# Masked cross-attention: probabilities of four heads side by side, streamed through each chunk of context rows

### What does this kernel compute?

```python
q = xn @ Wq * scale
kv = media @ Wkv
k, v = jnp.split(kv, 2, axis=-1)
q, k, v = (to_heads(q), to_heads(k), to_heads(v))
sim = jnp.einsum('bhid,bhjd->bhij', q, k)
sim = jnp.where(media_mask[:, None, None, :], sim, neg_inf)
sim = sim - jax.lax.stop_gradient(jnp.max(sim, axis=-1, keepdims=True))
attn = jax.nn.softmax(sim, axis=-1)
out = jnp.einsum('bhij,bhjd->bhid', attn, v)
...
return out @ Wout
```

### Which lines change?

The buffer of transposed probabilities, which held one head in each of two buffers, now holds four heads in each of two buffers, with the four heads of one chunk side by side. TensorE does the product once for every four heads: for each chunk, the context rows are loaded once and 400 columns are streamed, in place of 100 columns for each head. The product is done in the step of the fourth head. The semaphore `pv_done` now counts groups of four heads, and the waits on it are set to match.

```diff
-        probsT = [sb(f"probsT{i}", [D, 12, S]) for i in range(2)]
+        probsT = [sb(f"probsT{i}", [D, 12, 4, S]) for i in range(2)]
...
-                    sync.wait_ge(pv_done, (n - UN + 1) * H)
+                    sync.wait_ge(pv_done, (n - UN + 1) * 2)
...
                 u = t.back(4)
-                if u.exists(plan.items):
+                if u.phase(4) == 3 and u.exists(plan.items):
                     k, h, slot4 = u.index(), u.phase(H), u.phase(PER) // H
-                    if h % 4 == 0:
-                        at_least(pe, o_read, u.index(4) - plan.out_banks + 1)
-                    for g, cuts in enumerate(plan.groups):
-                        at_least(pe, pT_read, k * len(plan.groups) + g + 1)
-                        for j, (lo, size) in enumerate(cuts):
-                            c = 4 * g + j
-                            i = pe.matmul(out_bank(plan, h // 4)[:, (h % 4) * S:(h % 4 + 1) * S],
-                                          rows_in[slot4][0:size, c, :], probsT[u.phase(2)][0:size, c, :],
-                                          start=(c == 0), stop=(c == len(plan.cuts) - 1))
+                    at_least(pe, o_read, u.index(4) - plan.out_banks + 1)
+                    at_least(pe, pT_read, (k + 1) * len(plan.groups))
+                    for c, (lo, size) in enumerate(plan.cuts):
+                        i = pe.matmul(out_bank(plan, h // 4)[:, 0:4 * S], rows_in[slot4][0:size, c, :],
+                                      probsT[h // 4][0:size, c, :, :].rearrange("p h q -> p (h q)"),
+                                      start=(c == 0), stop=(c == len(plan.cuts) - 1))
                     i.then_inc(pv_done, 1)
...
                     k = u.index()
-                    at_least(act, pv_done, k - 1)
+                    h = u.phase(H)
+                    if h % 4 == 0:
+                        at_least(act, pv_done, u.index(4) - 1)
...
-                        act.activation(probsT[u.phase(2)][0:plan.part, 4 * g:4 * g + n_full, :],
+                        act.activation(probsT[h // 4][0:plan.part, 4 * g:4 * g + n_full, h % 4, :],
...
-                    at_least(dve, pv_done, k + 1)
+                    at_least(dve, pv_done, u.index(4) + 1)
```

More of the change, by code:

```diff
@@ L783, in step @@
                         if n_full < len(cuts):
-                            act.activation(probsT[u.phase(2)][0:plan.tail, 4 * g + n_full, :],
+                            act.activation(probsT[h // 4][0:plan.tail, 4 * g + n_full, h % 4, :],
                                            pT_bank[slot][0:plan.tail, n_full * S:(n_full + 1) * S], ACT.Copy)
-                        act.activation(probsT[u.phase(2)][0:plan.part, 4 * g:4 * g + n_full, :],
+                        act.activation(probsT[h // 4][0:plan.part, 4 * g:4 * g + n_full, h % 4, :],
                                        pT_bank[slot][0:plan.part, 0:n_full * S].rearrange("p (c q) -> p c q", c=n_full),
```

### Where does the old version spend its time?

How to read it: one execution, slowest core, us unless ns; L and a number is a source line. 1 busy time by engine, 2 the same in 40 slices (tenths; PEclk the granted TensorE clock), 3 DMA queues, 4 the chain that set the end, 5 groups by cost and what they waited for, 6 DMA issues and landing times. The chain is left out here.

```text
span 1792.4 us, 38602 instructions
## 1 busy us (share of the span) xinstructions
PE 1509.9 (84%) x10982; PEld 1214.2 (68%) x10983; DVE 1117.7 (62%) x3447; ACT 824.9 (46%) x2266; POOL 468.8 (26%) x585
## 2 busy tenths in 40 slices
PE   0899999699999998998409839999997999998553
PEld 0688787578888887887306628888875777776312
DVE  4688888545555553555604466666665666665876
ACT  0455555255655654665204425555552444443053
POOL 1555555110000002554362413333320000000022
PEclk9999999889999998999559959999998999999555
DMA  2000000010000000000511110000003222220001
GB/s 55 1 1 0 0 0 0 25 30 13 19 13 12 13 1 10 10 8 3 205 46 42 42 44 1 0 0 0 0 1 106 84 83 83 83 83 18 12 1 37
DMA packets 38281, 52.97 MB, mean 30 GB/s; under 512 B 10909, under 2 KB 28453, under 8 KB 37917
## 3 DMA queue, kind: packets, MB, share of 16 engines
q1 hardware_dynamic: 32834, 45.51, 8.2%
q0 software_dynamic: 3456, 5.20, 1.0%
q10 hardware_dynamic: 1882, 0.98, 0.2%
HBM read 44.16 MB, written 7.50 MB: 29 GB/s over the span
## 5 line engine op out<-in xcount | busy, mean ns | idle before, releaser
L470 POOL TENSOR_TENSOR a_kblk<-a_qk,all_headmask 128x1600 f32<-128x1600 f32 x64 | 183.2, 2863 | 197.6 <-ACT a_qk L326 195.1
L348 ACT ACTIVATE a_probs<-a_probs 100x400 f32<-100x400 f32 x256 | 137.5, 537 | 185.6 <-DVE a_probs L423 185.6
L282 PE MATMUL a_outp<-a_vone,a_probsT 128*100 128x100 f32 x2048 | 222.7, 252 | 0.0
L260 PE MATMUL a_scores<-a_kblk,a_qk 128*100 128x400 f32 x512 | 217.1, 506 | 2.8 <-POOL a_kblk L470 2.7
L420 DVE TENSOR_REDUCE a_top<-a_scores 100x4 f32<-100x400 f32 x256 | 145.8, 569 | 95.8 <-PE a_scores L260 90.8
L282 PEld LDWEIGHTS a_outp<-a_vone,a_probsT 128*100 128x100 f32 x2048 | 200.7, 168 | 0.1
L268 PEld LDWEIGHTS a_pT<-all_ident,a_probs 100*100 100x100 f32 x1024 | 109.5, 127 | 95.3 <-issue 94.6
L815 DVE CUSTOM_DVE_ANT_0 xa_probs<-xa_psum,xa_mask_add 100x420 f32<-100x420 f32 x128 | 76.2, 596 | 142.9 <-PE xa_psum L716 134.4
L423 DVE TENSOR_TENSOR a_probs<-a_scores,a_top 100x400 f32<-100x400 f32 x256 | 147.2, 575 | 26.1
L342 ACT ACTIVATE a_probsT<-a_pT 100x400 f32<-100x400 f32 x256 | 128.4, 502 | 65.4 <-PE a_pT L268 63.1
L740 PE MATMUL xa_psum<-xa_probsT,xa_rows 105*128 105x100 f32 x1024 | 135.1, 275 | 0.0
(11 more groups left out here) (393 smaller groups left out, 3219.7 us busy)
## 6 DMA issues: line engine op xcount, KB each, us to landing
cp_rows<-in_ctx SPq DMA_DIRECT2D x32, 704.0 KB
xa_rows<-in_ctx SPq DMA_DIRECT2D x16, 210.0 KB
routed<-er_spare_rows SPq DMA_DIRECT2D x1, 2064.0 KB, 7.6
ex_xin<-routed SPq DMA_DIRECT2D x8, 258.0 KB
ex_w<-in_L_ffn_W SPq DMA_DIRECT2D x2, 1024.0 KB
ex_b1row<-in_L_ffn_b SPq DMA_DIRECT2D x1, 2048.0 KB
ex_back<-answers SPq DMA_DIRECT2D x4, 400.0 KB
xb_rows<-in_ctx SPq DMA_DIRECT2D x16, 52.5 KB
```

Of the source, the lines that this page charges most:

```text
L260: pe.matmul(scores[t.phase(2)][0:S, 0:HG * S], qk[slot][:, 0, :], kblk[slot][:, HG * g:HG * g + HG, :], start=rotary, stop=True).then_inc( ...
L282: ins = pe.matmul(outp[slot][0:S, half * ROW:(half + 1) * ROW], probsT[u.phase(2)][:, h, :], vone[slot][:, hh, :], start=(hh % HALF == 0), ...
L348: act.activation(p, p, ACT.Exp, scale=SCALE).then_inc(exp_done, 1)
L470: pool.tensor_tensor(kblk[slot][:, :, :], q[:, 1:2, :].broadcast_to([D, H, S]), st.headmask[:, :].rearrange("p (h a) -> p h a", a=1).broad ...
```

### What were the times without the change?

| what | value |
|---|---|
| median of three runs | 1794.85 us |
| span of the profiled execution | 1792.4 us |
| TensorE matmul busy | 1509.9 us (84%) |
| TensorE weight load busy | 1214.2 us (68%) |
| VectorE busy | 1117.7 us (62%) |
| ScalarE busy | 824.9 us (46%) |
| GpSimd busy | 468.8 us (26%) |

### Faster or slower?

The kernel needs nearly the same time, 0.28% more.

The changed kernel takes 1799.12 us (median of 7 runs, 1797.59 to 1800.55) against 1794.73 us of the kernel before (7 runs): an estimated ratio of 1.0028, 95% interval 1.0018 to 1.0039 (all ratios here are estimated from the runs of both kernels, so they are not exactly the quotients of the medians). It is slower by a little over 4 us, where 27 us less were forecast.

The account below looks back on a forecast made before the run. The prediction took TensorE to bound the first pass, with other engines setting part of the pace in the second. It summed 1795 - 30 + 5 - 2 = 1768 us, with a range of 1759 to 1783 us.

Parts of the forecast that it names:

- TensorE sets the pace of the first pass, so what it saves there reaches the end: First pass: TensorE never idle, 305.4 us busy of 305.4, 2.39 us an item, so its gain should reach the end.
- Eight passes of 400 columns in place of thirty-two of 100 save 0.93 us a group, 30 us: First pass product: four heads cost 3.6 us now, 2.67 us grouped; 0.93 us times 32 groups gives 30 us.
- the 0.83 ns a column of the scores: First pass: scores, two passes of 420 columns in 0.70 us, gave the rate used for the 400-column passes.
- put down to the weight load: First pass: a short pass takes 0.112 us against 0.083 us for its 100 columns; weight load was given the rest.
- The block costs stalls of 0.15 us a group in the first pass, 5 us: First pass: the long product delays the next scores; lags hide most, leaving 0.15 us a group, 5 us.
- the forecast's 1.42 us: First pass: ScalarE's work an item, 181.7/128, set against 1.07 us of TensorE work in steps without product.
- The second pass gains 2 us: Second pass: four heads 0.88 us against 0.67 us, at most 7 us; other engines partly set the pace, so 2 us.
- The strongest way to a slower kernel: First pass: starved ScalarE and VectorE, refill 1.3 us a group, loss 0.4 us, 1807 us; slower by over 0.2%: chance 0.04.
- The sum: Whole kernel: 1795 - 30 (passes) + 5 (first-pass stalls) - 2 (second pass) = 1768 us.

Follow-up runs that it names:

- the grouping alone: Changed kernel with the product still in the step of the fourth head, but in passes of 100 columns, head after head: 1843.69 us, ratio 1.0268 to the kernel before.

### Why was the prediction wrong?

The main cause of the measured outcome: doing the product once for four heads puts it in one block of TensorE, and TensorE works its list in order, so the next scores, and with them VectorE, ScalarE and GpSimd, stand behind it. With the four heads grouped but the passes left at 100 columns the kernel took 1843.69 us, 49 us more than before, with the same matmuls in it; at full clock a sequence took 0.79 us more in the first pass and 1.65 us more in the second. (In its profiled execution, which took 1855.37 us, about 10 us were a lower granted clock of TensorE in the second pass.) The saving of the long passes in the first pass is real, 26 us. Waits at the block there took back 11 us of it, and the second pass, which lost 16.2 us, took more than the rest.

- *TensorE sets the pace of the first pass, so what it saves there reaches the end.* Right. With the long passes in the first pass alone, spread over four steps, and the output projection two steps later, a sequence there went from 19.71 to 18.09 us and the kernel took 1771.82 us.
- *Eight passes of 400 columns in place of thirty-two of 100 save 0.93 us a group, 30 us.* Nearly: 0.84 us a group by the length of the block, and 26 us by the time of a sequence (19.71 to 18.09 us) with the same passes spread over four steps. A block of eight took 2.76 us and not 2.67 us: 0.345 us a pass, 0.86 ns a column, where the forecast took the 0.83 ns a column of the scores. Why the short passes cost 0.112 us was put down to the weight load. By the Trainium skill, TensorE: Matmul & The Clock Gate, section LDWEIGHTS, a load takes its number of columns over 1.2 ns, an estimate of 0.107 us for the 128 columns of context here; the distance of 0.112 us between short passes agrees with it, and so do the transposes, with 105 columns loaded: 0.0875 us by the same estimate, 0.092 us apart in the trace, with 100 columns streamed in both. The load records themselves are longer, a mean of 0.192 us for the 128 columns of context, and overlap each other.
- *The block costs stalls of 0.15 us a group in the first pass, 5 us.* The mechanism was right and the size wrong. A sequence took 18.76 us with the block and 18.09 us with the same passes spread: 0.67 us a sequence, 0.33 us a group, 11 us in all. The steps without product hold 1.07 us of TensorE's work, and ScalarE has a mean of 1.47 us an item to do (the forecast's 1.42 us divided a window of some 124 items by 128). In the trace of the changed kernel TensorE waits ahead of each block, some 0.2 us at one and 0.5 us at the other of each sequence, and the wait that its profile names there is for ScalarE's copy of transposed probabilities.
- *The second pass gains 2 us.* This is the step that failed, with the wrong sign: it lost 16.2 us. The forecast compared the passes (0.88 us for four heads one by one, 0.67 us for four at once) and saw that other engines set part of the pace, but it did not ask in which steps. Counted from the scores of one head to those of the next, a sequence has eight steps. Three of them got shorter when their product of 0.22 to 0.31 us left them, by 0.6 us together. Three did not: two had lasted 0.80 and 0.82 us, in which the next maximum, exponential, reciprocal and division have to come round (they took 0.82 and 0.88 us without a product, so it had been free there), and one went from 0.49 to 0.74 us. The block of four heads, 0.74 us, stood just ahead of the second projection of the next sequence and just ahead of the output projection. These two steps grew by 0.73 and 0.69 us; 0.45 us of each is the longer product, and the rest is longer waits ahead of it. Moving that product two steps later and nothing else took the kernel from 1799.12 to 1784.07 us, and a sequence of the second pass from 10.65 to 9.38 us; putting the second pass back to one head a step gave 1783.56 us and 9.43 us. So even in the better place the longer passes did not earn the forecast's 2 us.
- *The strongest way to a slower kernel is the starving of the other engines in the first pass (1807 us, which leaves out the 2 us given to the second pass).* The mechanism is there, but not at that size and not where it decides: its 1.3 us a group were 0.33 us, the first pass stayed 15.3 us faster, and the second pass, to which no such loss was given, decided.
- The sum, mended: 1794.7 - 26 (passes) + 11 (block, first pass) + 16 (second pass) + 2 (from the first pass to the second) is 1798 us, against 1799.12 us measured. The terms are read from the traces of both kernels and of the runs, so this shows that none is missing and does not test them.

By the Trainium skill, TensorE: Matmul & The Clock Gate, section Step-by-step: what each phase is for, matmuls stay in program order and only weight loads are pulled ahead. The traces agree: the scores of the next step never start before the last pass of the block ahead of them, 2.65 us after the scores before in one stretch of the changed kernel's second pass, and 1.54 us after them at a block that the projections no longer follow.

By the Trainium skill, Perfetto Trace Analysis, section Optimizing Tensor Performance, larger matmuls are more efficient than smaller ones when possible. The pass agrees (0.345 us for 400 columns against 0.112 us for 100); the kernel as a whole did not follow, 1799.12 us against 1794.73 us, and here the measurement of the whole decides.

Open: how the 16 us of the second pass divide between product that is no longer hidden and the later restart of the other engines was not separated by a run. Nor is it shown what makes the better place better. It is not the projection behind the block by itself: of the two blocks that were moved, one still stood right ahead of a projection, and that step took 1.84 us against 1.39 us without a product, 0.45 us for a block of 0.70 us. Both moved blocks stand right behind a step of 0.27 or 0.28 us, in which TensorE did not wait, but no run tests that alone. Also open: the way from the last output projection of the first pass to the first matmul of the second took 7.25 us before and 9.10 to 9.55 us in the changed kernel and in the three faster ones (second pass put back; first pass spread over four steps; product of the second pass two steps later). TensorE is idle for 5.26 us ahead of that matmul in the kernel before and for 7.12 to 7.56 us in all five kernels with a grouped first pass; what adds the 2 us was not tried.

### What carries over to other kernels?

Before work of an in-order engine is gathered into one block, mark the steps in which it sets the pace and those in which it only waits for the others: work in the second kind can be free where it is (two of the eight steps here), and gathering it into the first kind makes it paid, even if it got cheaper. Keep the larger matmul, but cut the group along another dimension (here the chunks, one in each step) so that no step gets long (1771.82 us here), or try the block a step or two earlier or later and read each step again. Do this for each pass that the code serves; the second pass here has the same lines and the opposite limit.

### What did the hardware show that was not expected?

In the profiled execution of the grouping alone, TensorE's granted clock fell from 2.4 to 1.2 GHz again and again in the second pass (means of 0.83 to 0.96 in 10 us windows between windows at 1.00), though the engine was busy for 8.8 to 9.5 us of each 10 us from 740 to 880 us. The changed kernel, with two long passes in place of eight short ones in the same steps, held 1.00 from 689 to 849 us, though it was idle for 11% of that time. What tips it between the two was not isolated.
